# Where the next q is transposed in the dense up product, and what the first q's transposes wait for

## What was changed

Three edits. In the dense steps that have a next tile (10 to 14), the transposes of the next qz go behind the third quarter of the up product, after the transpose of the logits, and not behind the second. In the same steps VectorE does the rest of that q (qzT_lo) after top two and not before it. At the first q of all, the transposes wait for the first of the four m_lo and not for the fourth; the q projection behind them waits for the third.

```diff
             def dense_step(i):
                 a, b, c, d = SLOTS.get(i, NO_SLOTS)
-                if i + 1 < NT:
-                    rest_of_qz(i + 1)
                 if i == TG + 2:
                     make_tables()
                 for n in FINISH.get(i, NO_SLOTS)[0]:
                     finish(n)
                 top2(i)
+                if i + 1 < NT:
+                    rest_of_qz(i + 1)
                 scale_up(i)
                 for s in a:
                     block_slot(s)
...
                 if n == 0:
-                    pe.wait_ge(m_ready, KC)
+                    pe.wait_ge(m_ready, 1)
                 for k in range(KC):
                     last = nc.tensor.transpose(t_ps[region(n)][:, cols(k)], qz[:, cols(k)], ident[:])
                 last.then_inc(qz_transposed, 1)
...
                 if i + 1 < NT:
-                    experts_up(i, midway=lambda: transpose_qz(i + 1, (hT_lo_ready, dense(i) + 1)))
+                    experts_up(i, late=lambda: transpose_qz(i + 1, (hT_lo_ready, dense(i) + 1)))
                 else:
                     experts_up(i)
...
             transpose_h(TB + 1)
             transpose_qz(0)
+            pe.wait_ge(m_ready, KC - 1)
             times_q(TB)
             add_kv(TB, 0)
```

## The program it belongs to

```python
mod = (silu(c) @ wmod).reshape(2, 6, 1, 512)          # sa, ca, ga, sb, cb, gb
h = layernorm(x) * (1 + ca) + sa
q, k, v = elu(h @ Wq.T) + 1, elu(h @ Wk.T) + 1, h @ Wv.T   # per head of 32
kv = einsum('bhtd,bhte->bhde', k, v)
z = 1 / (einsum('bhtd,bhd->bht', q, k.sum(axis=2)) + 1e-6)
x = x + ga * (einsum('bhtd,bhde,bht->bhte', q, kv, z) @ Wo.T)
h = layernorm(x) * (1 + cb) + sb
# top two of softmax(h/|h| @ router), weights renormalised -> combine
for e in range(8):
    out += combine[:, e, None] * (h @ Wa[e] @ Wb[e])
x = x + gb * out
```

## Baseline

| | before |
|---|---|
| median of 3 runs | 433.54 us (431.61 to 435.35) |
| profiled execution, its own time | 433.75 us |
| span of the profile | 431.7 us |
| TensorE matmul busy | 406.8 us (94%) |
| VectorE busy | 344.0 us (80%) |
| GpSimd busy | 184.8 us (43%) |
| ScalarE busy | 161.6 us (37%) |
| chain that ended last | PE 39%, DVE 31%, issue 11%, POOL 7%, ACT 6%, DMA 4% |

### Profiler output for the unedited kernel

One profiled execution on the slowest core, in us unless ns is written; L12 is line 12 of the kernel. 1 busy time (PEld: TensorE's weight loads), 2 busy tenths in 40 slices (PEclk: granted clock), 3 DMA queues, 4 the chain that ended last, 5 costly groups with the idle time before them and its releaser, 6 DMA issues.

```text
span 431.7 us, 6901 instructions
## 1 busy us (share of the span) xinstructions
PE 406.8 (94%) x2131; PEld 326.0 (76%) x2131; DVE 344.0 (80%) x738; ACT 161.6 (37%) x338; POOL 184.8 (43%) x225
## 2 busy tenths in 40 slices
PE   5999999999899999999998989989999999999996
PEld 1578777886778888888775868767887887887876
DVE  6778988889797999999999875987637637637796
ACT  2836556634324332332433321243453443442101
POOL 0054444423544654664661421172474474462211
PEclk9999999999999999999999989999999999999999
DMA  7999800242041032021222935035145245132933
GB/s 272 390 388 395 310 0 0 97 172 121 19 144 49 26 49 27 27 49 25 30 58 55 396 27 196 24 75 148 55 144 149 62 140 170 37 131 79 375 132 147
DMA packets 27089, 55.98 MB, mean 130 GB/s; under 512 B 6637, under 2 KB 7021, under 8 KB 26288
## 3 DMA queue, kind: packets, MB, share of 16 engines
q1 hardware_dynamic: 21712, 43.21, 30.7%
q0 software_dynamic: 4192, 10.26, 8.1%
q10 hardware_dynamic: 1152, 2.10, 1.3%
HBM read 40.70 MB, written 16.70 MB: 133 GB/s over the span
## 4 chain that ended last, share of the span: by engine, by line
PE 39%; DVE 31%; issue 11%; POOL 7%; ACT 6%; DMA 4%; SPq 0%; ACTq 0%; POOLq 0%; DVEq 0%
PE bank L1534 10%; PE bank L1712 3%; PE bank L1780 3%; DMA x_blk<-h_rows,meta_blk 3%; PE bank L1753 3%; PE bank L1754 2%; DVE bn L1024 2%; DVE den L1165 2%; ACT hT_hi L725 2%; DVE q_ksum L1163 2%; PE bank L1789 2%; POOL var_eps L539 2%; PE bank L1795 2%; PE bank L1790 2%; DVE h L1043 2%
## 5 line engine op out<-in xcount | busy, mean ns | idle before, releaser
L1534 PE MATMUL bank<-w_hi,hT_hi 128*128 128x512 f32 x188 | 55.3, 416 | 0.0
L1534 PE MATMUL bank<-w_lo,hT_hi 128*128 128x512 f32 x188 | 50.8, 392 | 0.1
L1534 PE MATMUL bank<-w_hi,hT_lo 128*128 128x512 f32 x188 | 50.6, 391 | 0.0
L539 POOL TENSOR_SCALAR var_eps<-mean_var 128x1 f32<-128x1 f32 x24 | 14.4, 599 | 78.1 <-DVE mean_var L1027 77.7
L1534 PEld LDWEIGHTS bank<-w_lo,hT_hi 128*128 128x128 f32 x188 | 35.2, 188 | 8.4 <-DVE w_lo L1052 0.5
L1534 PEld LDWEIGHTS bank<-w_hi,hT_lo 128*128 128x128 f32 x188 | 35.2, 188 | 8.0 <-DVE hT_lo L1048 0.3
L637 POOL DMA_INDIRECT parts<-y_blk,meta_blk x23 | 23.9, 1041 | 39.6 <-DVE y_blk L1287 36.0
L1534 PEld LDWEIGHTS bank<-w_hi,hT_hi 128*128 128x128 f32 x188 | 32.8, 189 | 6.2 <-issue 1.4
L560 POOL TENSOR_TENSOR k_acc<-k_acc,k_sb 128x512 f32<-128x512 f32 x14 | 24.3, 1738 | 24.0 <-DVE k_sb L1077 24.0
L1043 DVE SCALAR_TENSOR_TENSOR h<-h,rstd,mods 128x512 f32<-128x512 f32 x24 | 24.6, 1023 | 9.7 <-POOL rstd L541 9.3
L629 POOL DMA_INDIRECT x_blk<-h_rows,meta_blk x23 | 23.8, 1033 | 15.0 <-DMA meta_blk<-slots 9.5
(11 more groups left out here) (231 smaller groups left out, 1002.0 us busy)
## 6 DMA issues: line engine op xcount, KB each, us to landing
xq<-x SPq DMA_DIRECT2D x18, 256.0 KB, 4.1
wmod_raw<-wmod SPq DMA_DIRECT2D x4, 1024.0 KB, 15.0
part<-parts SPq DMA_DIRECT2D x16, 256.0 KB, 5.4
out<-xq SPq DMA_DIRECT2D x15, 256.0 KB, 2.6
wmod_raw<-wmod SPq DMA_DIRECT2D x4, 512.0 KB, 5.3
wo_f<-wo SPq DMA_DIRECT2D x2, 1024.0 KB, 10.9
wa_raw<-wa SPq DMA_DIRECT2D x1, 2048.0 KB, 17.2
wb_raw<-wb SPq DMA_DIRECT2D x1, 2048.0 KB, 19.9
```

Source lines behind the costliest of these rows:

```text
L539: nc.gpsimd.tensor_scalar(var_eps[:], mean_var[:, 1:2], LN_EPS, None, ALU.add).then_inc(var_ready, 1)
L1534: last = mm(dst, part[:, cols(k)], w_of(k), start=(part is hi and w_of is w_hi_of and k == 0), stop=(part is passes[2][0] and w_of is pass ...
```

## Forecast, written ahead of the run

The prediction saw TensorE almost without a pause in dense steps 10 to 14, with VectorE's chain hanging on the first q. It summed 433.5 - 1.5 + 1.2 - 0.9 = 432.3 us, range 430.4 to 434.0.

## Timing with the edit

The kernel needs nearly the same time, 0.46% less.

| | before | after |
|---|---|---|
| median | 433.6 us (431.61 to 435.35, 9 runs) | 431.09 us (430.27 to 432.71, 9 runs) |
| ratio, 95% interval | | 0.9954 [0.9938, 0.9970] |
| profiled execution, its own time | 433.75 us | 432.71 us |
| span of the profile | 431.7 us | 430.8 us |
| TensorE matmul busy | 406.8 us | 406.2 us |

What follows compares the result with a forecast made beforehand.

Steps and rivals of the forecast that it cites:

- The term for steps 11 to 13: Dense steps 11 to 13: later transposes remove TensorE's wait for qz, 0.5 us saved per step, 1.5 us in all.
- a brake by VectorE: Steps 11 to 13: the scaling moves less than TensorE's start, as VectorE does 0.69 us more between top two and it.
- The term for step 10: Dense step 10: tables and top two precede the rest of q, so attention's third pass waits; 1.2 us lost.
- The term for the first q: First q: transposes wait for one m_lo, not four; VectorE's chain hangs on the q; 0.9 us saved.

## Afterwards

### Why the prediction was right in its range and wrong in its sizes

The forecast was 432.3 us, 1.2 us less than before, as a sum of three terms: 1.5 us saved in dense steps 11 to 13, 1.2 us lost in step 10, 0.9 us saved at the first q. The median was 431.09 us, 0.46% less than before (ratio 0.9954 [0.9938, 0.9970]); a second set of runs gave 0.9961 [0.9940, 0.9982]. The direction held and the time lay in the range, but the three terms did not come as forecast: the first was too small, the second left out the clock, and the third came in some executions only. That their errors point in opposite directions is in part luck.

**The main cause of the gain is the later transposes in the dense steps.** TensorE no longer stops there for VectorE's qz. With the first q's edits and the moved transposes, and VectorE's order left as it was, the kernel took 430.44 us; with the first q's edits alone, 433.13 us: 2.7 us for the transposes (ratios 0.9942 [0.9918, 0.9966] and 0.9999 [0.9974, 1.0024]). In all six profiles with the later transposes, steps 12 and 13 together took 62.7 to 63.4 us, and in the two without them 64.9 and 65.1 us. The dense edits alone, with VectorE's order moved too and the first q as before, gave only 0.9993 [0.9975, 1.0011], since the stall in step 10 and a clock fall behind it take most of the gain back.

**The term for steps 11 to 13 was sized too small.** The forecast took 0.5 us a step, from a wait of about 0.7 us and a brake by VectorE, whose scaling moves less than TensorE. The change's profile showed 1.14 and 1.07 us in steps 12 and 13, and 2.3 us for steps 11 to 13 together (97.01 us against 99.30). Two things were missed. The wait's entry says less than the wait costs, because it is counted from the modelled end of the last matmul: in step 11 the up product, from its first matmul to the transpose of the next block, took 7.76 us before (293.90 to 301.66) and 6.88 us after (295.39 to 302.27), 0.88 us less, where the entry had 0.65. And VectorE's scaling is no brake on TensorE, which goes on with block work and attention: in step 11 the scaling starts 1.08 us later than before (303.00 against 301.92) and the down product only 0.58 us (311.18 against 310.60). In step 11 the profile gave 0.82 us back, about as much as one late gather (0.87 us); such waits of up to 1.2 us were seen in different steps in different profiles, and why they come is left open.

**The term for step 10 was right as a delay, and incomplete.** VectorE makes the block tables and top two before the rest of q there, so attention's third pass waited (2.03 us in the profile) and the step ended 1.26 us later, where 1.2 had been forecast. What was not foreseen is that TensorE's clock can fall behind such a pause. With the dense edits alone the granted clock was 0.51 and 0.63 in the two windows behind the stall, the level of 1.2 GHz for part of them, and step 10 took 1.6 us more than in the change's profile, where the same stall had no fall behind it. Executions of the kernel before with and without a fall differ by 1.85 us. Two falls in one execution, by its mean clock, came in 9 of 39 executions of the kernels with this stall and in 1 of 52 without it; exactly one fall is about as common without it (30 of 52, against 21 of 39), so how often the stall brings one is not shown. With the rest of q put first in step 10 alone the stall is gone and the kernel took 429.26 us, ratio 0.9921 [0.9896, 0.9946]: about 1.4 us better than the change. Four of its six executions still had a fall, so that gain is mostly the delay itself.

**The term for the first q came only where VectorE was first.** The step was "VectorE's chain hangs on the q: 0.9 us saved". The q does come earlier, but VectorE's activation of it then meets GpSimd's split of wa. In the change's profiles the activation was held until the split was nearly over and took 1.81 and 1.82 us in place of 0.81, which used up the whole gain. With the first q's edits alone VectorE came first, took 0.69 us, and GpSimd's operation grew from 1.29 to 1.85 us instead. The activation has two inputs in SBUF, as the split has. The Trainium skill, "SBUF — State Buffer", section "Who interferes with whom", says that a VectorE instruction with two SBUF inputs contends with a GpSimd instruction that reads SBUF, and its section on the two separate sides, that the one that starts first keeps the shared ports for its whole length. This trace agrees: in each of these profiles one of the two kept its length and the other grew by 0.5 to 1.1 us, and in the kernel before VectorE's qzT_lo, with one input in PSUM, took its 0.68 us beside the split.

Where VectorE is first, or the split is moved away, the gain is real and lasts long. TensorE's transposes of the scaled up product near 251 us, in the first dense tiles, started at 250.36 to 250.47 us in the four profiles of such executions and at 251.27 and 251.43 us in the change's two, where the split was first (251.20 us before). At the end it is seen in one comparison and not in two others. The first q's edits alone gave 0.9999 [0.9974, 1.0024]; in their profile step 11 took 0.73 us longer than before, behind a gather 0.61 us late. Moving the split away left the time at 431.01 us (ratio 0.9954), that of the change. But on top of the dense edits, at the same mean clock, the first q's edits took off 1.4 us (430.82 us against 432.2 us, one fall) and 1.0 us (432.64 us against 433.62 us, two falls); over all executions the ratios are 0.9961 and 0.9993, with intervals that overlap. That would fit executions of the change in which VectorE is first, but the two that were profiled had the split first, so it is not shown. How much of the change's 2.0 us the first q carries stays open.

### What to carry to other kernels

A transposed operand that is ready late is best consumed as late as its own reader allows; but move only the consumer, and ask in each step what the producer's engine has ahead of the remaining work, since the one step with extra work (here the tables) turns into the new stall. Price a wait on TensorE by the distance between instructions before and behind it, not by the idle time in the entry. Where TensorE's clock falls in some executions only, compare executions at the same mean clock, and do not take one profile for all of them. When an engine's work moves earlier by under a microsecond, look at what GpSimd is doing at the new time.

### What the hardware showed that was not expected

- Pauses of TensorE of 1.84 to 2.03 us were followed by a fall of its clock to the lower level (1.2 GHz) in six cases of twelve: near 251 us in four of the eight profiles, and behind the stall of step 10 in two of the four that have it. Shorter pauses can have one behind them too: with the later transposes and VectorE's order as before, the granted clock was 0.55 and 0.60 in two windows from 288 us, behind waits of 0.92 and 1.09 us. In the kernel before, executions with a fall were 1.85 us longer than those without.
- VectorE's activation of q and GpSimd's split, recorded within 0.03 us of each other, behaved as if one held the other: 1.81 and 1.29 us in one order, 0.69 and 1.85 us in the other. The recorded starts (117.65 for GpSimd and 117.66 for VectorE where VectorE went first) do not tell which holds the other; the durations do.
